# Four chained transformer stages on one core: lane changes at every operation, inverse roots on GpSimd, and a third lane for the weighting half of each full attention

## The diff under test

1. `weave` and `beats_of` go; one `merge` walks two lanes (three on PE, DVE and ACT), and the strings of counts are all new. A step of a lane is now one operation nearly everywhere (a `yield` behind each), and no longer one beat.
2. The inverse root is started on GpSimd: the variance plus epsilon, then its power of -0.5; DVE makes one Newton step in place of a guess and three steps.
3. Full attention is split. `FullAttention` keeps the maxima; `Weighting`, in a third lane, has the exponentials, the value products and the finish. Its four transposes go to the value products' bank (bank 4) in place of a bank of the maxima.
4. The memsets of the stacks' constant rows on GpSimd move out of the first stage into a stage of their own, `StackRows`, after the first norm.

```diff
-def weave(order, first, second):
-    steps, one, two = counts(order), beats_of(first), beats_of(second)
-    for n in steps:
-        for _ in range(n):
-            next(two)
-        next(one, None)
+def runs(text, lanes):
+    lane = n = 0
+    for c in text:
+        n += DIGITS.index(c)
+        if c != "Z":
+            yield lane, n
+            lane, n = (lane + 1) % lanes, 0
+
+def merge(order, *programs):
+    for lane, n in runs(order, len(programs)):
         for _ in range(n):
+            next(programs[lane])
...
-        def inverse_root(ve, key, y, room, var, eps):
+        def inverse_root(ve, key, y, v, w):
-            ve.e.tensor_scalar(v, var, eps, None, ALU.add)
-            ve.e.tensor_scalar(w.bitcast(I32), v.bitcast(I32), 1, None, ALU.logical_shift_right)
-            ve.e.tensor_scalar(y.bitcast(I32), w.bitcast(I32), -1, ROOT_GUESS, ALU.mult, ALU.add)
-            for i in range(3):
-                newton_step(ve, key, y, v, w, 3 * i + 3)
+            ve.wait_ge(*pool_done[key, "root"])
+            yield from newton_step(ve, key, y, v, w, 0)
+
+        def root_guess(po, key, y, v, var, eps):
+            po.wait_ge(*vec[key, "means"])
+            po.e.tensor_scalar(v, var, eps, None, ALU.add)
+            po.e.tensor_tensor(y, v, minus_half[0:p, 0:n], ALU.pow)
...
+        class FullAttention(Attention):
+            def tensor(self, pe):
+                for beat in range(self.beats):
+                    if now := self.group(beat, 0, self.n):
+                        self.max_tile(pe, *now, turns)
+                        yield
+                    ...
+        class Weighting(Stage):
+            def tensor(self, pe):
+                for beat in range(attn.beats):
+                    if now := attn.group(beat, attn.exp_at, attn.n):
+                        attn.exp_tile(pe, *now)
+                        yield
+                    if now := attn.group(beat, attn.pv_at, attn.n):
+                        if now[1] % 4 == 0:
+                            attn.pv(pe, now[0], now[1] // 4)
+                            yield
+                    if now := attn.group(beat, attn.fin_at + attn.late, 1):
+                        g = now[0]
-                        bank = banks.take(self.bank("max", turns), (self.key, "turn", g), (vec, (self.key, "out", g)))
+                        bank = banks.take(attn.bank("pv", g), (attn.key, "turn", g), (vec, (attn.key, "out", g)))
+                        attn.finish_turn(pe, g, bank)
+                        yield
...
-            (of(0, "self2"), of(1, ("e", 1, "n"), ("e", 1)) + ..., [Rest(30), load_l2m, load_l3]),
+            (of(0, "self2"), of(1, ("e", 1, "n"), ("e", 1)) + ..., [Rest(30), load_l2m, load_l3], [Weighting(one_["self2"])]),
...
         def tensor_program(pe):
-            weave(ORDER["tensor"], *[[(s.tensor(pe), s.beats) for s in lane] for lane in lanes[0:2]])
+            merge(ORDER["tensor"], *[itertools.chain.from_iterable(s.tensor(pe) for s in lane) for lane in (lanes[0], lanes[1], lanes[3])])
```

More of the change, by code:

```diff
@@ L2 @@
+import itertools
 from contextlib import ExitStack
@@ L330, in counts @@
         if c != "Z":
-            yield n
-            n = 0
-def weave(order, first, second):
-    steps, one, two = counts(order), beats_of(first), beats_of(second)
-    for n in steps:
-        for _ in range(n):
-            next(two)
-        next(one, None)
-    assert all(next(p, "end") == "end" for p in (one, two))
-def merge(order, *lanes):
-    programs = [beats_of(parts) for parts in lanes]
-    for lane in order:
-        next(programs[int(lane)])
+            yield lane, n
+            lane, n = (lane + 1) % lanes, 0
+def merge(order, *programs):
+    for lane, n in runs(order, len(programs)):
+        for _ in range(n):
+            next(programs[lane])
     assert all(next(p, "end") == "end" for p in programs)
@@ L564, in pool @@
             def pool(self, po):
-                for i, (q, k) in enumerate(((q_buf[0], k_buf[0]), (q_buf[1], k_buf[1]), (window_q, window_k))):
-                    if i:
-                        po.wait_ge(*pool_done.latest)
+                po.e.memset(minus_half[:, :], -0.5).then_inc(*pool_done.tick("minus_half"))
+                yield
+        class StackRows(Stage):
+            def pool(self, po):
+                for i, (q, k) in ((2, (window_q, window_k)), (0, (q_buf[0], k_buf[0])), (1, (q_buf[1], k_buf[1]))):
+                    po.wait_ge(*pool_done.latest)
                     po.e.memset(k[BIAS_ROW:STACK, :, :], -1.0).then_inc(*pool_done.tick(("k_rows", i, 0)))
@@ L824, in tensor, with pool @@
                     yield
+            def pool(self, po):
+                b, lo, hi = self.b, self.tiles[0], self.tiles[-1] + 1
+                yield from rest(len(self.tiles) // 2)
+                root_guess(po, self.key, rstd[b][:, lo:hi], newton[b][:, 0, lo:hi], mv[b][:, lo:hi, 1], self.eps)
+                yield
             def normalize(self, ac, t):
@@ L934, in vector @@
                 for c, bl in self.items:
-                    if self.pace == 1:
-                        for _ in self.split(ve, c, bl):
-                            pass
-                        yield from rest(2)
-                    else:
-                        yield from self.split(ve, c, bl)
+                    yield from self.split(ve, c, bl)
             def split(self, ve, c, bl):
@@ L1293, in scalar, with exponentials @@
                     if now := self.group(beat, self.exp_at, self.n):
-                        g, i = now
-                        p = work[self.key, "prob", g, i]
-                        for f in p.free:
-                            ac.wait_ge(*f)
-                        ac.wait_ge(*exp_scores[self.key, g, i])
-                        ac.e.activation(p.ap[0:self.nk, :], banks[self.key, "exp", g, i].ap[0:self.nk, :], ACT.Exp).then_inc(
-                            *probs.tick((self.key, g, i)))
+                        self.exponentials(ac, *now)
+                        yield
                     if now := self.group(beat, self.fin_at, 1):
                         self.finish_copy(ac, now[0])
+                        yield
                     yield
+            def exponentials(self, ac, g, i):
+                p = work[self.key, "prob", g, i]
+                for f in p.free:
+                    ac.wait_ge(*f)
+                ac.wait_ge(*exp_scores[self.key, g, i])
+                ac.e.activation(p.ap[0:self.nk, :], banks[self.key, "exp", g, i].ap[0:self.nk, :], ACT.Exp).then_inc(
+                    *probs.tick((self.key, g, i)))
             def vector(self, ve):
@@ L1307, in vector @@
                     if now := self.group(beat, self.fin_at + self.late + 1, 1):
-                        self.finish_out(ve, now[0])
+                        yield from self.finish_out(ve, now[0])
                     if now := self.group(beat, self.rows_at + 2, 1):
-                        g = now[0]
-                        mp = max_parts.take(self.in_a, (self.key, g), (ld_m[self.q_lane(g)], (self.key, g)))
-                        for f in mp.free:
-                            ve.wait_ge(*f)
@@ L1314, in vector @@
-                        ve.wait_ge(*turned[self.key, "rows", g])
-                        src = banks[self.key, "rows", g].ap[0:PAIR * NT, 0:P]
-                        ve.e.tensor_copy(mp.ap[:, 0, :], src).then_inc(*vec.tick((self.key, "high", g)))
-                        ve.wait_ge(*vec[self.key, "high", g])
-                        ve.e.tensor_tensor(mp.ap[:, 1, :], src, mp.ap[:, 0, :], ALU.subtract).then_inc(*vec.tick((self.key, "rows", g)))
+                        yield from self.rows_of(ve, now[0])
@@ L1319, in vector @@
                     if now := self.group(beat, 0, self.n):
                         self.max_of(ve, *now)
-                    if now := self.group(beat, self.rows_at, 1):
-                        if self.kind == "full":
-                            g = now[0]
-                            m1 = max1.take(g % 2 + 2 * self.in_a, (self.key, g), (turned, (self.key, "rows", g)))
-                            for f in m1.free:
-                                ve.wait_ge(*f)
-                            ve.wait_ge(*maxima[self.key, g, self.n - 1])
-                            ve.e.tensor_reduce(m1.ap[:, :], max2[self.key, g].ap[:, :, :], AX_X, ALU.max).then_inc(
-                                *maxima.tick((self.key, g, "rows")))
@@ L1330, in vector, with rows_of @@
-                    yield
+                        yield
+                    yield
+            def rows_of(self, ve, g):
+                mp = max_parts.take(self.in_a, (self.key, g), (ld_m[self.q_lane(g)], (self.key, g)))
+                for f in mp.free:
+                    ve.wait_ge(*f)
+                ve.wait_ge(*turned[self.key, "rows", g])
+                src = banks[self.key, "rows", g].ap[0:PAIR * NT, 0:P]
+                ve.e.tensor_copy(mp.ap[:, 0, :], src).then_inc(*vec.tick((self.key, "high", g)))
```

(106 more changed lines are left out.)

311 lines of the change are left out of this document (165 added, 146 removed).

## The program it belongs to

```python
# L0: windows of 128, then top-16 cross attention, then a gated MLP
h = _ln(x) * (1 + sc) + sh
scores = jnp.einsum('bnqhd,bnkhd->bnhqk', q, k) / jnp.sqrt(D)     # in each window
o = jnp.einsum('bnhqk,bnkhd->bnqhd', jax.nn.softmax(scores, axis=-1), v)
top_s, top_i = jax.lax.top_k(scores, TOPK)                        # the cross attention of L0
x = x + (jax.nn.silu(a) * b @ w_m2 + b_m2) * g_mlp
# L1: attention to a small bank, three gated experts, a gate
refined_delta = g * (routed @ out_w + out_b)
# L2 and L3: full self-attention, cross attention to 77 tokens, MLP with gelu
def _ln(x, w):
    var = jnp.mean(jnp.square(x - mu), axis=-1, keepdims=True)
    return (x - mu) * jax.lax.rsqrt(var + EPS) * w
s = jnp.einsum('bqhd,bkhd->bhqk', q, k) * scale
s = jnp.where(mask, s, jnp.finfo(s.dtype).min)                    # L2 only
return jnp.einsum('bhqk,bkhd->bqhd', jax.nn.softmax(s, axis=-1), v)
```

## Baseline

| | |
|---|---|
| median of 3 runs | 2639.07 us |
| the profiled execution: own time, span | 2630.6 us, 2629.3 us |
| PE busy | 2351.1 us (89%), 13127 matmuls |
| DVE busy | 1735.2 us (66%) |
| ACT busy | 1274.3 us (48%) |
| POOL busy | 342.0 us (13%) |
| mean granted TensorE clock | 0.951 |
| chain that ended last, by engine | PE 68%, DVE 18%, ACT 5%, DMA 3%, issue 3%, POOL 1% |

### Profiler output for the unedited kernel

How to read it: one execution, slowest core, us unless ns; L and a number is a source line. 1 busy time by engine, 2 the same in 40 slices (tenths; PEclk the granted TensorE clock), 3 DMA queues, 4 the chain that set the end, 5 groups by cost and what they waited for, 6 DMA issues and landing times.

```text
span 2629.3 us, 37218 instructions
## 1 busy us (share of the span) xinstructions
PE 2351.1 (89%) x13127; PEld 1217.6 (46%) x13127; DVE 1735.2 (66%) x5398; ACT 1274.3 (48%) x2434; POOL 342.0 (13%) x350
## 2 busy tenths in 40 slices
PE   6787788988997979999979999988989989999987
PEld 2565345555554545454434445542334332333554
DVE  6667976775324765578677675758786678874563
ACT  2334444542232224555536565545656636676553
POOL 3102442342200200000100000010001010001011
PEclk9899898999997979999989999998999989999998
DMA  5666430000001230002331100043130032110120
GB/s 188 165 180 192 127 99 15 21 21 5 13 1 32 93 46 13 25 13 61 117 92 42 44 13 13 13 136 91 42 68 17 25 114 73 50 44 7 49 69 16
DMA packets 150926, 160.65 MB, mean 61 GB/s; under 512 B 33391, under 2 KB 120258, under 8 KB 150476
## 3 DMA queue, kind: packets, MB, share of 16 engines
q1 hardware_dynamic: 150740, 158.28, 21.1%
HBM read 97.39 MB, written 60.19 MB: 60 GB/s over the span
## 4 chain that ended last, share of the span: by engine, by line
PE 68%; DVE 18%; ACT 5%; DMA 3%; issue 3%; POOL 1%; SPq 1%; ACTq 0%; DVEq 0%; POOLq 0%
PE bank L1285 10%; PE bank L1257 8%; PE bank L1232 8%; PE bank L1798 7%; PE bank L1819 5%; PE bank L1261 4%; PE bank L2273 4%; DVE max L1358 3%; PE bank L894 3%; PE bank L2450 3%; PE bank L1720 3%; PE bank L2275 2%; PE bank L1102 2%; DVE stats L779 1%; ACT work L1299 1%
## 5 line engine op out<-in xcount | busy, mean ns | idle before, releaser
L1299 ACT ACTIVATE work<-bank 128x512 f32<-128x512 f32 (+1 forms) x1216 | 691.0, 596 | 439.9 <-PE bank L1261 203.5
L1355 DVE CUSTOM_DVE_ANT_0 bank<-bank,weights 128x512 f32<-128x512 f32 x512 | 347.1, 702 | 115.8 <-PE bank L1232 114.3
L1232 PE MATMUL bank<-k_stack,q_stack 97*128 97x512 bf16 x896 | 354.6, 401 | 60.5 <-DVE max L1358 27.0
L1358 DVE TENSOR_REDUCE max<-bank 128x1 f32<-128x512 f32 x512 | 330.6, 683 | 74.0 <-PE bank L1232 71.7
L1257 PE MATMUL bank<-q_stack,k_stack 99*128 99x512 bf16 x896 | 342.2, 386 | 11.8 <-ACT work L1299 8.1
L1798 PE MATMUL bank<-hT,weights 128*128 128x512 f32 x512 | 252.8, 608 | 8.5 <-ACT work L1844 4.0
L1232 PEld LDWEIGHTS bank<-k_stack,q_stack 97*128 97x128 bf16 x896 | 88.5, 99 | 285.7 <-DVE max L1358 125.9
L1261 PEld LDWEIGHTS bank<-ident_b,weights 128*128 128x128 bf16 x2048 | 158.5, 97 | 100.2 <-issue 5.2
L1819 PE MATMUL bank<-weights,work 128*128 128x256 f32 x768 | 195.3, 385 | 4.5 <-DVE work L1879 3.9
L1261 PE MATMUL bank<-ident_b,weights 128*128 128x128 bf16 x2048 | 198.8, 219 | 0.0
L1819 PEld LDWEIGHTS bank<-weights,work 128*128 128x128 f32 x768 | 140.3, 190 | 75.7 <-issue 32.9
(11 more groups left out here) (242 smaller groups left out, 3602.4 us busy)
## 6 DMA issues: line engine op xcount, KB each, us to landing
q_stack<-parts_q SPq DMA_DIRECT2D x60, 384.0 KB, 4.0
parts_q<-parts SPq DMA_DIRECT2D x46, 384.0 KB, 2.6
k_stack<-parts_k SPq DMA_DIRECT2D x40, 384.0 KB, 5.0
weights<-parts_q SPq DMA_DIRECT2D x36, 384.0 KB, 3.7
parts_q<-parts SPq DMA_DIRECT2D x46, 256.0 KB, 2.9
parts_k<-parts SPq DMA_DIRECT2D x24, 384.0 KB, 2.6
parts_k<-parts SPq DMA_DIRECT2D x24, 256.0 KB, 2.9
weights<-in_L_e_w SPq DMA_DIRECT2D x12, 512.0 KB, 5.8
```

The source lines that it names most:

```text
L1232: m = pe.e.matmul(bank.ap[:, :], self.q(g)[0:MAX_ROW, h, qt * P:(qt + 1) * P], k_stacks[self.key, g].ap[0:MAX_ROW, h, half * BLK:(half + 1 ...
L1299: ac.e.activation(p.ap[0:self.nk, :], banks[self.key, "exp", g, i].ap[0:self.nk, :], ACT.Exp).then_inc(*probs.tick((self.key, g, i)))
L1355: ve.e.tensor_tensor_reduce(bank[:, :], bank[:, :], mask_bias[:, qt, half * BLK:(half + 1) * BLK], 1.0, -3.4e38, ALU.add, ALU.max, to).the ...
L1358: ve.e.tensor_reduce(to, bank[:, :], AX_X, ALU.max).then_inc(*maxima.tick((self.key, g, i)))
```

## A guess before measuring

The prediction took TensorE to bound the kernel, busy in 2351 of 2629 us. From 2639 us it took off 22 (norms), 26 (maxima banks) and 3 (roots) and added 13 (bank 4): 2601 us, range 2555 to 2655.

## On the chip

Faster: a run takes 2.6% less time than it did.

The changed kernel took 2565.11 us (median of four runs, 2561.84 to 2574.79) beside 2636.38 us for the kernel before on the same chip: a ratio of 0.9739, with a 95% interval of 0.9704 to 0.9774. The profiled execution took 2567.3 us.

A forecast was written before the change was run, and what follows sets the result against it.

The forecast's parts named there:

- only its 278 us of idle time can come back: Whole kernel: TensorE is busy in 2351 of 2629 us with unchanged matmuls, so only its 278 us idle is recoverable.
- Half of the idle time of the norms' transposes comes back, 22 us: Norms: transposes wait 44.0 us for normalized rows; the other lane's matmuls can cut a norm apart, returning 22 us.
- Half of the waits for a bank whose maximum is not taken comes back, 26 us: Score tiles: waits of 27.3 and 25.2 us for a bank with its maximum not taken; half returns, 26 us.
- The roots are worth 3 us: 26 inverse roots: 46 us of DVE saved, but GpSimd operations and engine changes join the chain; gain 3 us.
- Bank 4, held until the output is written, costs 13 us: Value products: bank 4 held some 3 us per group, mostly hidden; 0.4 us for each of 32 groups, 13 us.
- The strongest way to the other side: Value products wait for bank 4, exponentials lack buffers, new order gives nothing: 2703 us; slower by over 0.5% had chance 0.21.
- halves of three wait rows: Half of TensorE's waits for normalized rows (44.0 us) and maxima banks (27.3 and 25.2 us): 22 and 26 us.

## Looking back

### Why the forecast of 2601 us had the right side and was 36 us too high

The main cause: the new order of the operations (the sequence in which each engine runs them), from the first full attention on. With the new roots and the new bank but the old order the kernel took 2642.0 us, with the new order 2565.1 us, and with the new order only behind the first 960 us 2570.1 us. In this sequence of steps the whole gain is 77 us for the order and 12 us for the roots, less 16 us for the bank. The parts depend on the sequence: the new order and the new bank with the old roots took 2593.5 us, 44 us less than the kernel before, and the new roots in that order then gave 28 us. Either way the order is the largest part. By which waits it works is shown only in part, see steps 1 and 3.

Point by point:

1. *TensorE bounds, its matmuls stay, so only its 278 us of idle time can come back.* The bound is right; the second half failed. In the four stretches of 1199 to 2422 us, idle time gave 40 us and busy time of nearly the same matmuls another 19 us (1125.6 to 1106.7 us). Busy time is not work at full pace: records of matmuls that follow each other at once overlap (the 896 maxima matmuls kept their mean, 401 and 399 ns, and their busy time fell from 354.6 to 331.7 us), and the granted clock rose in two of the four stretches (0.94 to 0.97 and 0.96 to 0.97). This term of 19 us was missing from the sum.

2. *Half of the idle time of the norms' transposes comes back, 22 us.* Mis-sized: this wait went from 44.0 to 34.5 us, 9.5 us, and the 9.5 us were worth next to nothing. 34.8 of the 44.0 us lie in the first 1199 us, whose two stretches gave nothing (619 and 580 us became 620 and 583 us), and the kernel with the old order kept for the first 960 us has 43.0 us of this wait and took only 5 us more.

3. *Half of the waits for a bank whose maximum is not taken comes back, 26 us.* The size of the wait hit, partly by luck: 52.5 us became 25.2 us. But one of its two reasons, that the turned sums free a bank of the maxima, gave nothing where it was tried: in the old order these waits are 49.8 us with the sums in bank 4 and 49.3 us without. And 8.6 of the 27.3 us lie in the stretch before 1200 us, which did not get shorter. In the four stretches behind it the wait fell by 18.6 us, while they shrank by 59 us: the other 21 us of idle time are many smaller waits (the exponential matmuls' for ScalarE went from 11.1 to 7.0 us), and 19 us are busy time.

4. *The roots are worth 3 us.* Mis-sized. The operations that the roots lost are 48 us of DVE, about as forecast (46 us); with longer scalings against it, DVE was busy 43.0 us less. In the old order the new roots gave 12 us, with the moved memsets' cost in it. In the new order, going back to the old root (ten of its twelve operations in one piece) cost 28 us, in an order made for the new one. GpSimd's power took 1376 ns, and still the way from a norm's last mean to its root became shorter, 108 to 88 us over 28 roots in the old order. So the two changes of engine did not eat up the gain, as the forecast took them to. Whether the shorter way or DVE's freed time gave the 12 us is not separated.

5. *Bank 4, held until the output is written, costs 13 us.* The sum hit for the order that it was worked out on, by luck: putting the turned sums into bank 4 in the old order cost 16 us, but not as 0.4 us for each of 32 groups. Three waits of a group's first value product for DVE's output make 13.8 us, the longest 8.1 us. In the new order no such wait is left; what the bank costs or gives there was not measured.

6. *The strongest way to the other side: the value products wait for bank 4, 2 us for each of 32 groups.* It did not come, not even in the old order, where three groups waited and not 32.

Sum by the runs: 2638 - 12 + 16 - 77 = 2565 us. The forecast's 2601 us had 29 us less for the order (22 and 26 us against 77 us), 9 us less for the roots and 3 us less of cost for the bank, from a start 1 us higher. The order was undercounted since the forecast took halves of three wait rows for all that it can reach.

What stays open: how much of the 77 us needs lane changes inside a beat (a beat is what the kernel before issues in one piece) or the third lane, and how much a better order of whole beats could give. Making 129 of VectorE's beats whole cost 25 us, 249 beats on three engines 48 us, and tying the last attention's maxima matmuls to its exponentials 28 us; but a control that shifts VectorE's operations as far and keeps them spread cost 56 us. Each of these kernels disturbs an order that fits, and none has an order made for its rule. The new order with the turned sums back in a bank of the maxima was not tried.

### What to carry to other kernels

When engines run fixed sequences that wait for each other, the sequence is a lever of its own: here it was worth 77 us of 2642 us with the same operations, and a shift of 969 of VectorE's steps by two or three places on average took 56 us of that back. So time a structural change together with an order made for it: the same bank change cost 16 us in the old order and showed no wait in the new one. The other way round, a part is only worth what it is worth in its order: the new roots gave 12 us in the old order and 28 us in the new one, which was made for them. And do not count a shorter wait as gain before the stretch around it is shorter: in the first 620 us here TensorE's idle time fell by 10 us, its busy time for the same matmuls rose by 11 us, and the stretch took as long as before.

### What the runs showed of the hardware that was not expected

**GpSimd stops DVE's normalization.** In the kernel before, the norm's 136 scalings took a mean of 436 ns; in the changed one:

```profile
L750 DVE TENSOR_SCALAR work<-x,mean_var,rstd 128x256 f32<-128x256 f32 x136 | 71.4, 549 | 28.5 <-PE bank L772 27.2
```

By the records of both engines, the 97 scalings with GpSimd idle took a mean of 409 ns and the 39 that met a GpSimd instruction 897 ns, up to 1973 ns (in the kernel before 407 ns for 102 and 520 ns for 34). The memsets of the stacks' rows, which the change moved behind the root of the first norm, do it from the start, and the first norm's eight scalings took 14.3 us in place of 4.8 us (timeline of the changed kernel):

```profile
19.51 1.83 POOL L515 MEMSET weights<- 1x2048 bf16 x1
20.12 3.27 DVE L750 TENSOR_SCALAR work<-x,mean_var,rstd 128x256 f32<-128x256 f32 x2
...
23.57 5.51 DVE L750 TENSOR_SCALAR work<-x,mean_var,rstd 128x256 f32<-128x256 f32 x3
25.19 1.84 POOL L515 MEMSET q_stack<- 1x2048 bf16 x1
```

Three scalings took 5.51 us in place of 1.23 us, and each of them ended 0.15 to 0.16 us behind the end of a memset. The Trainium skill, "SBUF — State Buffer", section "Who interferes with whom" and the part "SBUF: two separate sides", says that DVE's two-port operations and any GpSimd instruction share a pair of ports as an exclusive lock, held for the whole instruction. If the scaling runs as such a two-port operation, which no run here shows by itself, the trace agrees: a scaling that began 0.02 us behind a memset of 1.84 us took 1.97 us.

**The clock fell where TensorE starved.** Where a norm of the second lane meets the last full attention, TensorE was busy for 15.6 us of 25 us at a mean granted clock of 0.73, with 13.7 us at the lower of its two levels, 1.2 GHz. In the next 120 us it was busy for 113.3 us at 1.00 (both of the kernel before):

```profile
2145.00:2170.00 25.00, 15.60 (x52) 6.39 (x51) 23.03 (x61) 4.86 (x10) 0.00 (x0) 0.73 0.00 1
```

```profile
2170.00:2290.00 120.00, 113.28 (x643) 35.46 (x641) 99.42 (x191) 83.66 (x153) 0.00 (x0) 1.00 0.22 64
```

A maxima matmul took 0.61 us at the lower level in the first stretch and 0.39 us in the second. The change did not cure it: around the same norm, 24 us of the changed kernel have a granted clock of 0.72. Whether the slower matmuls lengthen the kernel there is not shown, since DVE was busy for 23.0 of the 25 us.
